# The last layer's expert results added to two sets of rows, summed on VectorE and stored

## The chip, the cores and the metric

One core of one Trainium2 chip runs the whole program. The metric is the device time of one execution in microseconds. Three runs of the kernel before took 1962.43, 1966.29 and 1978.75 us; the median, 1966.29 us, is the time before.

## The reference, cut to what matters

Four layers run over T = 2048 tokens of D = 256 floats. Each layer is a small attention-like step and then a mixture of experts: a shared expert (not in layer 1) and the best 2 of 8 experts for each token, weighted by a gate. The last layer's second half is, in short:

```python
weights = zeros_like(router_probs).at[arange(T)[:, None], topk_idx].add(topk_probs)
shared_out = gelu(flat @ sw1 + sb1) @ sw2 + sb2
h1 = gelu(einsum('td,edh->teh', flat, rw1) + rb1)
expert_out = einsum('teh,ehd->ted', h1, rw2) + rb2
x = x + tanh(g_ffn[3]) * (shared_out + einsum('ted,te->td', expert_out, weights))
```

Here D = 256, the hidden size of this layer is 512 and `flat` is the layer-normed x. All is float32. The result of the program is x after this line.

## The kernel before, in words

**Slots.** Only the chosen expert of a token is computed. The 4096 (token, expert) pairs are sorted by expert into slots, padded so that each tile of 128 slots (a slot tile) belongs to one expert. There are SLOT_TILES = 39 of them in each layer. `idx` holds for each slot the token's row number, or one of 128 pad rows behind the T real ones; `gate` holds the weight. Both are made on VectorE in `slots` (L1597 to L1603).

**Rows in DRAM.** `xn_rows` holds the normed tokens, `y_rows` (4992 rows of 1 KB) the sum. The x of a token with the shared expert's part is stored to row `token` of `y_rows` first (SyncE, L330; counted by `xb_stored`). Then each slot tile's result is added to the same array.

**One slot tile in the last layer**, by engine. GpSimd gathers 128 rows of `xn_rows` into an x buffer (`gather`, L491 to L496). TensorE turns them (`take`, L947), multiplies up into 512 hidden columns (`upward`, L566, 8 matmuls that the trace records as 16), ScalarE applies Gelu with the bias (L1013, 4 instructions), TensorE multiplies down (L580, 8 records), VectorE adds the expert's bias (L1629), multiplies by the gate (L1631) and so writes one of NB[3] = 4 y buffers (`ysl`: two in `tiles`, two in `misc`). GpSimd then issues an indirect DMA with an add that goes from the y buffer to the 128 rows of `y_rows` (`scatter`, L498 to L505). VectorE also copies each tile's up weights (L1613) and the turned x (L1608).

**What orders it.** GpSimd issues in the order gather(j + 5), scatter(j). Two slots of one token can lie in different tiles, and a DMA add reads, adds and writes, so scatter j waits until scatter j - 1 has landed: the semaphore `added` counts 16 for each landed scatter, and L502 waits for 16 x (tiles so far). The same count tells VectorE when a y buffer is free (L1627). At the start of the next layer SyncE waits for all scatters and reads `y_rows` into X (L294 to L296, four DMAs of 512 KB, helper L271).

**The end.** After the last scatter of the last layer SyncE waits for `added` to be complete (L351) and copies the 2048 real rows of `y_rows` to `out` in four DMAs from DRAM to DRAM (L353), and waits for them.

**GpSimd at a layer's start.** After the last scatter of layer 1 its next work is layer 2's small reciprocal-root steps (`rstd_a`, L391 to L395), which wait for VectorE's statistics of X.

Of the kernel before, what the change touches and what calls it, by code (L numbers as in the profile page):

```python
# [7 lines left out]
F32 = mybir.dt.float32  # L8
I32 = mybir.dt.int32
U32 = mybir.dt.uint32  # L10
# [3 lines left out]
P = 128  # L14
# [4 lines left out]
T = B * S  # L19
NT = T // P  # L20
# [6 lines left out]
SLOT_TILES = T * TOPK // P + E - 1  # L27
ROWS = SLOT_TILES * P
# [5 lines left out]
LAYERS = 4  # L34
# [15 lines left out]
CH = 8  # L50

ROWS_ALL = T + P


def bass_flamingo_moe_kernel(nc, a, out, xn_tokens, xn_rows, y_rows):
    with ExitStack() as ctx:
        def sb(name, shape, dt=F32):
            return ctx.enter_context(nc.sbuf_tensor(name, shape, dt))

        def sem(name):  # L60
            return ctx.enter_context(nc.semaphore(name))

        def sems(name, n=2):
            return [sem(f"{name}{k}") for k in range(n)]

        X = sb("X", [P, NT, D])
        W = sb("W", [P, max(WSLOTS[l] * WSIZE[l] for l in range(LAYERS))])
        arena = sb("arena", [P, 4 * 1024])
# [30 lines left out]
        zb = sb("zb", [P, 2 * P], mybir.dt.bfloat16)  # L99
# [16 lines left out]
        ybuf = tiles[:, 2 * D:4 * D].rearrange("p (u n) -> p u n", u=2)  # L116
        XT = arena[:, :].rearrange("p (i k t n) -> p i k t n", i=NP, k=DK, t=2)
        XF = X[:, :, :].rearrange("p i d -> p (i d)")
        qkvo = arena[:, 2048:4096].rearrange("p (w k n) -> p w k n", w=4, k=DK)
        qT = arena[:, 0:512].rearrange("p (u c n) -> p u c n", u=2, c=DK)  # L120

# [42 lines left out]
        t1, t3 = E * WSIZE[2], Q0[3] + 7616  # L164
        W3x = W[:, t3 + 4096:t3 + 5120].rearrange("p (w k n) -> p w k n", w=2, k=DK)
        rowB = W[:, t3 + 5120:t3 + 5632].rearrange("p (b n) -> p b n", b=B)
        b3row = W[:, t3 + 5632:t3 + 5888]
        w1 = [[arena[:, 0:2048]] * 2, [W[:, t1 + 2048 * u:t1 + 2048 * (u + 1)] for u in range(2)],
              [arena[:, 0:2048]] * 2, [W[:, t3 + 1024 * u:t3 + 1024 * (u + 1)] for u in range(2)]]
        hT = [misc[:, 0:2048].rearrange("p (u n) -> p u n", u=2), XF[:, 0:1024].rearrange("p (u n) -> p u n", u=2),  # L170
              misc[:, 0:2048].rearrange("p (u n) -> p u n", u=2), misc[:, 0:1024].rearrange("p (u n) -> p u n", u=2)]
        half = XF[:, 1024:2048].rearrange("p (u n) -> p u n", u=2)
        b2b = [None, None, XF[:, 0:E * D], W[:, t3 + 2048:t3 + 2048 + E * D]]
        b2s = misc[:, 2048:2304]
# [8 lines left out]
        ysl = [ybuf[:, 0, :], ybuf[:, 1, :], misc[:, 1536:1792], misc[:, 1792:2048]]  # L183
# [9 lines left out]
        x_in, ctx_in, w_shared, w_in = sems("x_in", NT // 4), sem("ctx_in"), sem("w_shared"), sem("w_in")  # L193
# [23 lines left out]
        xs_in, et_done, exT_ready = sems("xs_in", 4), sem("et_done"), sem("exT_ready")  # L217
        w1_ready, u_done, half_ready, hT_ready = sem("w1_ready"), sem("u_done"), sem("half_ready"), sem("hT_ready")
        d_done, y_ready, y_sum = sem("d_done"), sem("y_ready"), sem("y_sum")
        xb_stored, added = sem("xb_stored"), sem("added")  # L220
        out_stored = sem("out_stored")
        v_step = [sem(f"v_step{l}") for l in range(LAYERS)]
        mx1, route, simset, gate_in, vready = sem("mx1"), sem("route"), sem("simset"), sem("gate_in"), sem("vready")
        last_keys = sem("last_keys")
# [1 line left out]
        def wait(eng, s, value):  # L226

            if value > 0:
                eng.wait_ge(s, value)

        class Steps:
# [4 lines left out]
            def then(self, ins):  # L236
                self.mark(ins)
                self.eng.wait_ge(self.s, self.count)
# [24 lines left out]
        NB = [2, 2, 2, 4]  # L263
# [5 lines left out]
        def _(sp):  # L269
# [78 lines left out]
                    sp.wait_ge(xb_stored, 16 * NT * (l + 1))  # L348
                    sp.dma_start(b2b[2], a["b2_2"][0:E * D].partition_broadcast(P)).then_inc(b2_in, 16)

            sp.wait_ge(added, 16 * SLOT_TILES * LAYERS)  # L351
            for k in range(4):
                sp.dma_start(out[k * T // 4:(k + 1) * T // 4, :], y_rows[k * T // 4:(k + 1) * T // 4, :]).then_inc(out_stored, 16)  # L353
            sp.wait_ge(out_stored, 16 * 4)

        @block.gpsimd
        def _(pool):
# [29 lines left out]
            st.then(pool.memset(misc[:, 0:D], 0.0))  # L387
            pool.dma_start(xn_rows[T:ROWS_ALL, :], misc[:, 0:D]).then_inc(pad_in, 16)
            pool.dma_start(y_rows[T:ROWS_ALL, :], misc[:, 0:D]).then_inc(pad_in, 16)

            def rstd_a(l, n, at, w):  # L391

                pool.wait_ge(sa_ready, C0[l] + n + 1)
                st.then(pool.tensor_scalar(VT[:, at:at + w], MV[:, at:at + w, 1], 1e-5, None, ALU.add))
                pool.tensor_tensor(RSTD[:, at:at + w], VT[:, at:at + w], mhalf[:, 0:w], ALU.pow).then_inc(ra_ready, 1)  # L395
# [11 lines left out]
            for l in range(LAYERS):  # L407
# [9 lines left out]
                if l == 1:  # L417
# [52 lines left out]
                            normg(i - 1)  # L470
                    normg(NT - 1)
                if l == 2:
                    def reduce(b):
                        pool.wait_ge(red_ready, b + 1)
                        pool.partition_all_reduce(small[:, 6 + b:7 + b], small[:, 4 + b:5 + b], P,
                                                  bass.bass_isa.ReduceOp.max).then_inc(red_done, 1)
                    rstd_a(2, 0, 0, 2)
                    rstd_a(2, 1, 2, 2)
                    for s in range(NP + 5):
                        if s + 2 < NP:  # L480
                            rstd_a(2, s + 2, 2 * (s + 2), 2)
                        if s % NPB == 0 and 0 < s <= NP:
                            reduce(s // NPB - 1)
                        if s >= 5:
                            rstd_g(2, s - 5, 2 * (s - 5), 2)
                        if 0 < s <= NP:
                            pool.wait_ge(x_half, s)
                            pool.tensor_tensor(X[:, 2 * s - 2:2 * s, :], X[:, 2 * s - 2:2 * s, :],
                                               qvrow.unsqueeze(1).to_broadcast([P, 2, D]), ALU.add).then_inc(qv_done, 1)

                def gather(j):  # L491
                    u = j % NB[l]

                    wait(pool, et_done, SLOT_TILES * l + j - NB[l] + 1 if j >= NB[l] else 0)
                    pool.indirect_dma_start(xsl[u], None, xn_rows[0:ROWS_ALL, :],  # L495
                                            bass.IndirectOffsetOnAxis(ap=idx[:, j:j + 1].bitcast(U32), axis=0)).then_inc(xs_in[u], 16)  # L496

                def scatter(j):  # L498
                    u = j % NB[l]
                    pool.wait_ge(y_ready, E0[l] + NS[l] + j + 1)  # L500

                    wait(pool, added, 16 * (SLOT_TILES * l + j))  # L502
                    pool.indirect_dma_start(y_rows[0:ROWS_ALL, :],  # L503
                                            bass.IndirectOffsetOnAxis(ap=idx[:, j:j + 1].bitcast(U32), axis=0),
                                            ysl[u], None, compute_op=ALU.add).then_inc(added, 16)  # L505
# [8 lines left out]
                for j in range(NB[l] + 1):  # L514
                    gather(j)
                pool.wait_ge(xb_stored, 16 * NT * (l + 1))
                for j in range(SLOT_TILES):
                    if j + NB[l] + 1 < SLOT_TILES:
                        gather(j + NB[l] + 1)
                    scatter(j)  # L520
# [622 lines left out]
        def _(v):  # L1143
            for l in range(LAYERS):
                stp = Steps(v, v_step[l])
                then = stp.then
                tgx, tgf = tg[:, l:l + 1], tg[:, LAYERS + l:LAYERS + l + 1]
                n, e0, ns, up = ETILES[l], E0[l], NS[l], UP[l]
# [51 lines left out]
                if l == 0:  # L1200
# [11 lines left out]
                    for s in range(NP + 2):  # L1212
# [8 lines left out]
                        if 0 < s <= NP:  # L1221
                            p = s - 1
# [6 lines left out]
                            for t in range(2):  # L1229
                                i = 2 * p + t  # L1230
# [4 lines left out]
                if l == 1:  # L1235
# [85 lines left out]
                    for i in range(NT):  # L1321
                        u = i % 2
# [28 lines left out]
                if l == 2:  # L1351
# [44 lines left out]
                    for s in range(NP + 6):  # L1396
# [25 lines left out]
                        if 0 < s <= NP:  # L1422
                            p = s - 1
# [4 lines left out]
                        if 5 <= s < NP + 5:  # L1428
                            p = s - 5
# [7 lines left out]
                        if s >= 7:  # L1437
                            p = s - 7
# [5 lines left out]
                if l == 3:  # L1444
# [16 lines left out]
                    for s in range(NP + 1):  # L1461
# [8 lines left out]
                        if s < NP:  # L1470
                            v.wait_ge(o_done, NP + NT + s + 1)
                            for t in range(2):
                                i = 2 * s + t
# [14 lines left out]
                if l == 2:  # L1488
                    p = NP - 1
# [107 lines left out]
                def slots():  # L1597
                    v.wait_ge(inv_done, l + 1)
                    tok, pad = ps[7][:, 256:256 + SLOT_TILES], R[:, 832:832 + SLOT_TILES]
                    then(v.tensor_scalar(pad, tok, 0.0, pads[:, 0:1], ALU.is_equal, ALU.mult))  # L1600
                    stp.mark(v.scalar_tensor_tensor(idx[:, :], tok, -1.0, pad, ALU.add, ALU.add))
                    then(v.tensor_copy(gate[:, :], ps[7][:, 256 + SLOT_TILES:256 + 2 * SLOT_TILES]))
                    v.engine_nop().then_inc(idx_ready, 1)  # L1603

# [15 lines left out]
                def slot_rows(j):  # L1620
                    y = ysl[j % NB[l]]
                    acc = ps[4 + 2 * bank_set(l, ns + j)][:, 0:D]
                    if l >= 2:
                        e = v.value_load(etab[0:1, j:j + 1], min_val=0, max_val=E - 1)
                    wait(v, d_done, e0 + ns + j + 1)

                    wait(v, added, 16 * (SLOT_TILES * l + j - NB[l] + 1) if j >= NB[l] else 0)  # L1627
                    if l >= 2:
                        then(v.tensor_tensor(y, acc, b2b[l][:, bass.ds(e * D, D)], ALU.add))  # L1629
                        acc = y  # L1630
                    v.tensor_scalar(y, acc, gate[:, j:j + 1], None, ALU.mult).then_inc(y_ready, 1)  # L1631
# [36 lines left out]
                for j in range(SLOT_TILES):  # L1668
# [5 lines left out]
                        hidden(j + 1)  # L1674
                    slot_rows(j)
                v.wait_ge(y_ready, e0 + n)


# [67 lines left out]
```

## Time and profile before

| | |
|---|---|
| runs, us | 1962.43, 1966.29, 1978.75 |
| the profiled execution, its own time | 1970.35 us |
| its span, first to last instruction | 1968.6 us |
| TensorE busy, granted clock | 1765.5 us (90%), 0.933 |
| GpSimd busy | 648.2 us (33%) |
| last layer, slot tiles: first and last scatter issued | 1774.9 us, 1955.5 us |

The profile counts time from the span's start. PE is TensorE, PEld its weight loads, ACT is ScalarE, DVE is VectorE, POOL is GpSimd, SP is SyncE. A Q behind an engine's name is its sequencer. An indirect DMA's time on POOL is only the making of its descriptors; the transfer is the DMA's own.

### The profile page before, as it was taken

What the parts mean: (1) busy time and instruction counts of PE and PEld (TensorE: products, weight loads), DVE (VectorE), ACT (ScalarE), POOL (GpSimd) and SP (SyncE); (2) the same over time, 40 slices, a digit from 0 to 9 for tenths busy, and PEclk for the clock granted to TensorE, in tenths of its full rate; (3) what the DMA queues carried; (4) which work ended last, traced back from release to release, by engine and by line L of the source; (5) the groups of instructions that cost most, each with busy time, mean ns of one, the idle gap of its engine ahead of it and who ended that gap; (6) DMA issues with size and microseconds to landing.
All of it is one profiled execution on the core that took longest, in us unless ns stands there. A gap on an engine that the chain in (4) does not pass through costs nothing.

```text
span 1968.6 us, 31716 instructions
## 1 busy us (share of the span) xinstructions
PE 1765.5 (90%) x11324; PEld 1575.4 (80%) x11324; DVE 828.2 (42%) x1750; ACT 478.1 (24%) x1536; POOL 648.2 (33%) x643
## 2 busy tenths in 40 slices
PE   7999999999899995899978898979999978989883
PEld 4898899998677775799966687879999965879773
DVE  4341222223688875455543333513333333554431
ACT  2421111111555550011101112313233311313220
POOL 2000233333576661344641110003333331015553
PEclk9999999999899995899987789999999985989997
DMA  7032222222610001232235000332222235113333
GB/s 293 22 119 107 60 38 34 37 38 54 256 33 27 27 26 46 59 49 49 49 78 215 6 17 22 116 131 33 34 37 39 39 97 219 41 41 55 54 55 75
DMA packets 67175, 139.20 MB, mean 71 GB/s; under 512 B 9373, under 2 KB 55761, under 8 KB 62097
## 3 DMA queue, kind: packets, MB, share of 16 engines
q0 software_dynamic: 31584, 43.70, 13.2%
q1 hardware_dynamic: 35441, 93.48, 12.6%
q8 instruction: 97, 1.59, 0.3%
q14 instruction: 53, 0.43, 0.1%
HBM read 99.66 MB, written 39.58 MB: 71 GB/s over the span
## 4 chain that ended last, share of the span: by engine, by line
PE 79%; DMA 7%; DVE 6%; issue 4%; ACT 2%; POOL 1%; SPq 1%; POOLq 0%; DVEq 0%; ACTq 0%
PE ps L566 30%; PE ps L580 25%; DMA y_rows<-tiles,idx 3%; PE ps L700 3%; PE ps L671 2%; PE ps L938 2%; PE ps L947 2%; PE ps L686 1%; DMA W<-in_w 1%; DMA y_rows<-misc,idx 1%; PE ps L531 1%; PE ps L907 1%; PE ps L546 1%; DVE W L1297 1%; DVE xn L1266 1%
## 5 line engine op out<-in xcount | busy, mean ns | idle before, releaser
L580 PE MATMUL ps<-W,misc 128*128 (+1 forms) x2200 | 506.9, 382 | 26.8 <-ACT misc L1013 13.4
L580 PEld LDWEIGHTS ps<-W,misc 128*128 128x128 f32 x2200 | 406.8, 191 | 83.6 <-issue 20.5
L503 POOL DMA_INDIRECT y_rows<-tiles,idx x137 | 230.9, 1686 | 499.9 <-DVE tiles L1631 449.5
L566 PEld LDWEIGHTS ps<-xT,arena 128*128 128x128 f32 x2496 | 297.4, 196 | 24.5 <-issue 20.7
L566 PE MATMUL ps<-xT,arena 128*128 128x128 f32 x2496 | 298.3, 279 | 19.3 <-issue 11.7
L1013 ACT ACTIVATE misc<-ps,b1T 128x128 f32<-128x128 f32 x660 | 182.3, 378 | 503.4 <-PE ps L566 503.3
L495 POOL DMA_INDIRECT tiles<-xn_rows,idx x137 | 138.1, 1008 | 333.6 <-DVEq L1603 232.8
L566 PEld LDWEIGHTS ps<-xT,W 128*128 128x128 f32 x1872 | 224.8, 195 | 8.2 <-issue 4.5
L566 PE MATMUL ps<-xT,W 128*128 128x128 f32 x1872 | 225.7, 278 | 3.3 <-issue 3.1
L1613 DVE COPY arena<-W 128x2048 f32 x78 | 102.9, 1320 | 234.8 <-PE ps L566 226.3
L566 PEld LDWEIGHTS ps<-arena,W 128*128 128x128 f32 x1280 | 152.7, 197 | 5.3 <-issue 3.9
L566 PE MATMUL ps<-arena,W 128*128 128x128 f32 x1280 | 155.6, 281 | 1.4 <-issue 1.4
L999 ACT ACTIVATE misc<-ps 128x512 f32<-128x512 f32 x110 | 59.7, 595 | 341.8 <-PE ps L566 341.8
L1608 DVE COPY xT<-ps 128x256 f32<-128x256 f32 x156 | 65.3, 418 | 112.6 <-PE ps L947 96.5
L1059 ACT ACTIVATE W<-W,negm 128x154 f32<-128x154 f32 x256 | 104.5, 413 | 5.1 <-DVE negm L1290 5.1
L437 POOL TENSOR_TENSOR W<-W,misc 128x1024 f32<-128x1024 f32 x32 | 70.0, 2188 | 80.3 <-ACT W L1059 79.3
L1613 DVE COPY W<-W 128x2048 f32 (+1 forms) x78 | 76.4, 980 | 25.5 <-issue 25.3
L1631 DVE TENSOR_SCALAR tiles<-ps,gate 128x256 f32<-128x256 f32 x78 | 37.7, 484 | 108.8 <-PE ps L580 102.5
L671 PE MATMUL ps<-W,arena 128*128 128x462 f32 (+1 forms) x192 | 74.0, 523 | 0.3 <-ACT arena L1051 0.3
L580 PE MATMUL ps<-W,X 128*128 x312 | 73.7, 380 | 0.0
L700 PEld LDWEIGHTS ps<-tiles,W 128*128 128x128 f32 x512 | 62.6, 196 | 10.3 <-DVE W L1297 9.8
L700 PE MATMUL ps<-tiles,W 128*128 128x16 f32 x512 | 63.9, 262 | 5.9 <-DVE W L1297 5.9
(263 smaller groups left out, 1944.9 us busy)
## 6 DMA issues: line engine op xcount, KB each, us to landing
W<-in_w SPq DMA_DIRECT2D x18, 2048.0 KB, 14.9
W<-in_w SPq DMA_DIRECT2D x8, 1536.0 KB, 17.6
W<-in_w SPq DMA_DIRECT2D x9, 1024.0 KB, 17.6
y_rows<-X SPq DMA_DIRECT2D x64, 128.0 KB, 1.7
xn_rows<-W SPq DMA_DIRECT2D x24, 256.0 KB, 2.1
X<-y_rows SPq DMA_DIRECT2D x12, 512.0 KB, 6.0
tiles<-xn_rows,idx POOLq DMA_INDIRECT x137
y_rows<-tiles,idx POOLq DMA_INDIRECT x137, 3.8
```

The lines of the kernel that those rows point to most:

```text
L437: m = pool.tensor_tensor(dst, PR[:, u, c * HC:(c + 1) * HC, k0:k1], side[:, u, k0:k1].unsqueeze(1).to_broadcast([P, HC, k1 - k0]), ALU.mult)
L495: pool.indirect_dma_start(xsl[u], None, xn_rows[0:ROWS_ALL, :], bass.IndirectOffsetOnAxis(ap=idx[:, j:j + 1].bitcast(U32), axis=0)).then_i ...
L503: pool.indirect_dma_start(y_rows[0:ROWS_ALL, :], bass.IndirectOffsetOnAxis(ap=idx[:, j:j + 1].bitcast(U32), axis=0), ysl[u], None, compute ...
L566: m = pe.matmul(ps[2 * u + c // 4][:, c % 4 * P:(c % 4 + 1) * P], W[:, E * WSIZE[l] + at:E * WSIZE[l] + at + P] if i < ns else w1[l][(i - ...
L580: m = pe.matmul(ps[4 + 2 * bank_set(l, i)][:, 0:D], hT[l][:, i % 2, c * P:(c + 1) * P], W[:, bass.ds(e * WSIZE[l] + (DK * up + c * D), D)] ...
L671: pe.matmul(ps[2 + g][:, 0:n * S2], qT[:, i % 2, c, :], KBD[:, c, i // NTB, 3 * g:3 * g + n, :].rearrange("p h s -> p (h s)"), start=True, ...
L700: m = pe.matmul(ps[7][:, at:at + w], PT[:, g, j * P:(j + 1) * P], Vh[:, b, 0, at:at + w], start=False, stop=False)
L999: m = act.activation(hT[0][:, h, k * 512:(k + 1) * 512], ps[2 * u + k][:, :], ACT.Silu)
L1013: m = act.activation(hT[l][:, h, c * P:(c + 1) * P], ps[2 * u + c // 4][:, c % 4 * P:(c % 4 + 1) * P], ACT.Relu if l == 2 else ACT.Gelu, b ...
L1059: m = act.activation(PR[:, u, hh, :], PR[:, u, hh, :], ACT.Exp, bias=negm[:, u, hh:hh + 1], accum_out=rs[:, u, hh:hh + 1])
L1608: v.tensor_copy(xT[:, j % 2, :, :].rearrange("p k n -> p (k n)"), ps[5][:, 0:D]).then_inc(exT_ready, 1)
L1613: v.tensor_copy(w1[l][j % 2][:, 0:DK * up], W[:, bass.ds(e * WSIZE[l], DK * up)]).then_inc(w1_ready, 1)
```

## The change

In layer 3 the slot tiles with an even number add to rows 0 to 2175 of `y_rows` as before; those with an odd number add to a second set that begins at row ROWS_ODD = 2432. Each set has its own semaphore, so a scatter waits for the one two tiles earlier. The second set is filled with zeros by one GpSimd DMA at the start of layer 2. At the end SyncE reads both sets into SBUF (X, and `odd` in `arena`), VectorE adds them in four parts and SyncE stores each part to `out`.

```diff
+ROWS_ODD = ROWS // 2 - ROWS // 2 % P
...
+        odd = arena[:, :].rearrange("p (i d) -> p i d", i=NT)
...
+        idx_odd = W[:, t3 + 5888:t3 + 5888 + SLOT_TILES].bitcast(I32)
...
-            sp.wait_ge(added, 16 * SLOT_TILES * LAYERS)
-            for k in range(4):
-                sp.dma_start(out[k * T // 4:(k + 1) * T // 4, :], y_rows[k * T // 4:(k + 1) * T // 4, :]).then_inc(out_stored, 16)
+            sp.wait_ge(added, 16 * (SLOT_TILES * 3 + (SLOT_TILES + 1) // 2))
+            for k in range(NT // 4):
+                x_rows(k, y_rows)
+            sp.wait_ge(added_odd, 16 * (SLOT_TILES // 2))
+            for k in range(NT // 4):
+                sp.dma_start(odd[:, 4 * k:4 * k + 4, :], y_rows[ROWS_ODD + 4 * k * P:ROWS_ODD + (4 * k + 4) * P, :]
+                             .rearrange("(i p) d -> p i d", p=P)).then_inc(odd_in[k], 16)
+            for k in range(NT // 4):
+                sp.wait_ge(sum_ready, k + 1)
+                sp.dma_start(out[4 * k * P:(4 * k + 4) * P, :].rearrange("(i p) d -> p i d", p=P),
+                             X[:, 4 * k:4 * k + 4, :]).then_inc(out_stored, 16)
...
                 if l == 2:
+                    pool.dma_start(y_rows[ROWS_ODD:ROWS_ODD + ROWS_ALL, :].rearrange("(p i) (h n) -> p (i h) n", p=P, h=2),
+                                   zb[:, :].bitcast(F32).unsqueeze(1).to_broadcast([P, 2 * (NT + 1), P])).then_inc(odd_zero, 16)
...
                 def scatter(j):
                     u = j % NB[l]
                     pool.wait_ge(y_ready, E0[l] + NS[l] + j + 1)
-
-                    wait(pool, added, 16 * (SLOT_TILES * l + j))
+                    if l == 3 and j % 2:
+                        wait(pool, added_odd, 16 * (j // 2))
+                        pool.indirect_dma_start(y_rows[0:ROWS_ODD + ROWS_ALL, :],
+                                                bass.IndirectOffsetOnAxis(ap=idx_odd[:, j:j + 1].bitcast(U32), axis=0),
+                                                ysl[u], None, compute_op=ALU.add).then_inc(added_odd, 16)
+                        return
+
+                    wait(pool, added, 16 * (SLOT_TILES * l + (j // 2 if l == 3 else j)))
...
                 pool.wait_ge(xb_stored, 16 * NT * (l + 1))
+                if l == 3:
+                    pool.wait_ge(odd_zero, 16)
...
                     stp.mark(v.scalar_tensor_tensor(idx[:, :], tok, -1.0, pad, ALU.add, ALU.add))
+                    if l == 3:
+                        stp.mark(v.scalar_tensor_tensor(idx_odd, tok, float(ROWS_ODD - 1), pad, ALU.add, ALU.add))
...
-                    wait(v, added, 16 * (SLOT_TILES * l + j - NB[l] + 1) if j >= NB[l] else 0)
+                    if l < 3:
+                        wait(v, added, 16 * (SLOT_TILES * l + j - 1) if j > 1 else 0)
+                    elif j >= NB[3]:
+                        v.wait_ge(added_odd if j % 2 else added, 16 * (SLOT_TILES * 3 * (1 - j % 2) + (j - NB[3]) // 2 + 1))
...
+            for k in range(NT // 4):
+                v.wait_ge(x_in[k], 16 * (LAYERS + 1))
+                v.wait_ge(odd_in[k], 16)
+                v.tensor_tensor(X[:, 4 * k:4 * k + 4, :], X[:, 4 * k:4 * k + 4, :], odd[:, 4 * k:4 * k + 4, :],
+                                ALU.add).then_inc(sum_ready, 1)
```

## Rows read from the trace of the kernel before

**Rows 1.** The page, chain that ended last over the whole span, by engine.

```profile
PE 79%; DMA 7%; DVE 6%; issue 4%; ACT 2%; POOL 1%; SPq 1%; POOLq 0%; DVEq 0%; ACTq 0%
```

**Rows 2.** The chain from 1774 us on: start, duration, what; one undisturbed tile.

```profile
1775.60 1.73 PE ps L580 x8
1777.33 1.78 PE ps L566 x16
1779.12 0.22 PE ps L947 x2
1779.34 1.73 PE ps L580 x8
```

**Rows 3.** The chain later in the same stage: two scatters in a row.

```profile
1897.60 0.72 issue
1898.32 3.72 DMA y_rows<-misc,idx
1902.08 0.73 issue
1902.81 4.11 DMA y_rows<-misc,idx
```

**Rows 4.** Line L503 from 1774 to 1960 us: durations, who waited, landing.

```profile
L503 POOL DMA_INDIRECT y_rows<-tiles,idx x20: 1552/1670/2047, 1774.9 to 1951.2; - x20
L503 POOL DMA_INDIRECT y_rows<-misc,idx x19: 1552/1588/2002, 1784.0 to 1955.5; - x19
...
  POOL y_rows L503: 56.8, 28
...
DMA to landing us min/median/max: 3.6/3.9/5.2
```

**Rows 5.** Timeline of POOL: start, duration, line, idle before, releaser.

```profile
1893.28 1.59 POOL L503 DMA_INDIRECT y_rows<-tiles,idx  x1 [2.09 <-issue]
1895.17 0.99 POOL L495 DMA_INDIRECT misc<-xn_rows,idx  x1 [0.30 <-issue]
```

**Rows 6.** Timeline early in the stage: a gated result, its scatter, ScalarE's part.

```profile
1774.23 0.35 DVE L1631 TENSOR_SCALAR tiles<-tiles,gate 128x256 f32<-128x256 f32 x1
1774.86 1.62 POOL L503 DMA_INDIRECT y_rows<-tiles,idx  x1 [5.00 <-DVE tiles L1631]
...
1775.52 1.14 ACT L1013 ACTIVATE misc<-ps,b1T 128x128 f32<-128x128 f32 x4 [2.75 <-PE ps L566]
```

**Rows 7.** Two stretches of the stage: length, busy per engine, PEclk, DMA share, GB/s.

```profile
1774.00:1811.00 37.00, 37.00 (x260) 34.95 (x259) 18.85 (x40) 11.51 (x40) 21.49 (x16) 1.00 0.35 56
1811.00:1955.00 144.00, 113.28 (x708) 97.39 (x706) 51.84 (x110) 30.89 (x108) 75.57 (x55) 0.97 0.33 52
```

**Rows 8.** Timeline of the end: the last scatter and SyncE's four copies.

```profile
1955.50 1.55 POOL L503 DMA_INDIRECT y_rows<-misc,idx  x1 [2.76 <-DMA y_rows<-tiles,idx]
1959.22 2.52 SPq L353 DMA_DIRECT2D out_x<-y_rows  x4
```

**Rows 9.** Line L271, the reads of y_rows into X: landing of all sixteen.

```profile
DMA to landing us min/median/max: 3.9/6.0/7.4
```

**Rows 10.** Windows during layer 2's read of y_rows, columns as in rows 7.

```profile
1029.40:1031.40 2.00, 0.00 (x0) 0.00 (x0) 1.88 (x8) 0.00 (x0) 0.74 (x2) 0.50 1.05 337
```

**Rows 11.** The page, DMA issues: count, KB each, median us to landing.

```profile
y_rows<-X SPq DMA_DIRECT2D x64, 128.0 KB, 1.7
xn_rows<-W SPq DMA_DIRECT2D x24, 256.0 KB, 2.1
```

**Rows 12.** Groups on DVE by shape: count, busy us, mean ns, idle before.

```profile
L1590 DVE TENSOR_TENSOR W<-count,W 128x1024 f32<-128x1024 f32 x16 | 18.5, 1221 | 0.1
L1601 DVE SCALAR_TENSOR_TENSOR idx<-ps,W 128x39 int32<-128x39 f32 x4 | 0.8, 199 | 0.1
```

**Rows 13.** The chain at the start of layer 2: start, duration, what.

```profile
1028.19 7.58 DMA b1T<-in_b
1035.78 0.02 issue
1035.80 0.61 ACT W L1092
```

**Rows 14.** Timeline at the start of layer 2, POOL and PE.

```profile
1021.47 1.55 POOL L503 DMA_INDIRECT y_rows<-tiles,idx  x1 [2.89 <-DMA y_rows<-tiles,idx]
...
1030.57 0.23 POOL L394 TENSOR_SCALAR VT<-MV 128x2 f32<-128x2 f32 x1 [7.55 <-DVE MV L1159]
...
1032.65 1.09 PE L531 MATMUL ps<-ident,W 128*128 128x128 f32 x4 [4.16 <-DVE W L1169]
```

**Rows 15.** Timeline of POOL in layer 1: two direct DMAs in a row.

```profile
544.14 0.62 POOL L422 DMA_DIRECT2D misc<-in_mask  x1
544.76 0.57 POOL L423 DMA_DIRECT2D misc<-in_side  x1
```

More of the change, by code:

```diff
@@ L219, in bass_flamingo_moe_kernel @@
         d_done, y_ready, y_sum = sem("d_done"), sem("y_ready"), sem("y_sum")
-        xb_stored, added = sem("xb_stored"), sem("added")
-        out_stored = sem("out_stored")
+        xb_stored, added, added_odd, odd_zero = sem("xb_stored"), sem("added"), sem("added_odd"), sem("odd_zero")
+        out_stored, odd_in, sum_ready = sem("out_stored"), sems("odd_in", NT // 4), sem("sum_ready")
         v_step = [sem(f"v_step{l}") for l in range(LAYERS)]
```

## The prediction

> **What bounds the kernel now.** I read the page's chain first: over the whole span it runs through TensorE [rows 1]. That average hides the stage that the change is made in, so I asked for the chain of the last layer's slot tiles alone. Up to about 1811 us it is TensorE only: one tile is 1.78 us up, 0.22 us turning and 1.73 us down, a period of 3.73 us [rows 2]. After that, with the four y buffers full, the same chain goes from scatter to scatter: about 3.7 to 4.1 us from a scatter's start to its landing, then 0.73 us until GpSimd starts the next [rows 3]. The 39 scatters start between 1774.86 and 1955.50 us, so one comes every (1955.50 - 1774.86)/38 = 4.75 us [rows 6, 8]. GpSimd waited for an earlier scatter 28 times, 56.8 us in all [rows 4]. The two stretches show the same from TensorE's side: fully busy for 37 us at a granted clock of 1.00, then 113 of 144 us at 0.97 [rows 7]. So this stage is bound by the landing of one serial chain of scatters, and TensorE, at 3.73 us a tile, stands right behind it.
>
> **The stage with two chains.** With a scatter waiting for the one two tiles back, one chain gives a tile every (3.9 + 0.73)/2 = 2.3 us [rows 3, 4]. What is late next? TensorE at 3.73 us. GpSimd is closer than it looks: per tile it spends some 1.63 us on the scatter (medians 1.67 and 1.59), 0.30 us, 0.99 us on the gather and again about 0.3 us, 3.2 us together [rows 4, 5]. ScalarE's four Gelus take 1.14 us of each 3.73 [rows 6], VectorE was busy 18.85 of 37 us at TensorE's pace [rows 7]. So I take 3.73 us. In the trace the first result is ready at 1774.58 and its scatter starts 0.28 us later [rows 6]. Tile j's downward part then ends at 1773.60 + 3.73 j; of the last two tiles I take off the missing turning and upward parts (2 x 0.22 + 1.78 us), so tile 38's ends at 1773.60 + 38 x 3.73 - 2.2 = 1913.1. VectorE adds about 1.0 us as for tile 0. At the end scatter 37 is in GpSimd's way: it starts at about 1912.7, lasts 1.6, and scatter 38 starts at about 1914.6 instead of 1955.50 [rows 8]: -40.9 us. With two scatters in flight I let the last land 0.3 us later: -40.6. VectorE's waits for a y buffer go: the scatter four tiles back started nearly 15 us before. The clock stays at the level that rows 7 show for the fully busy stretch.
>
> The bounds: a period of 3.7 us can't be beaten, so no more than 42 us. From the other side, if every scatter took GpSimd its longest, 2.05 us, and the gap before a scatter stayed at 0.7 us, its cycle would be 2.05 + 0.30 + 0.99 + 0.73 = 4.07 us [rows 3 to 5], 38 x 0.34 = 13 us less gain: 28 us.
>
> The durations of the scatters differ by 0.5 us [rows 4], and the longer ones lie beside VectorE's copies of float32 weights. The Trainium skill (SBUF — State Buffer, section on two separate sides) says that such a copy locks GpSimd out of the port over which it writes descriptors, and that a DMA from GpSimd then seems blocked. By that rule alone a faster pace makes GpSimd the bound; it is the second rival below.
>
> **The tail.** Now: SyncE issues at 1959.22 and the span ends at 1968.6, 9.4 us [rows 8]. The last tile, 38, is even, so both reads start only after the last scatter. From the same moment, t0: the reads of 512 KB take 0.5 us each to issue and land after 3.9 to 7.4 us [rows 9], so that the fourth lands at about 1.5 + 7.4 = 8.9. The second four queue behind them at the 337 GB/s at which layer 2 reads the same rows with its engines fully busy [rows 10]: 2.1 MB / 337 GB/s = 6.2 us, the last at 15.1. VectorE's add of 128x1024 takes about 1.2 us (a two-source operation of this shape took 1221 ns), and an unhindered 512 KB store about 2.9 us, stretched from 1.7 us for 128 KB and 2.1 us for 256 KB [rows 11, 12]. That path ends at 15.1 + 0.2 + 1.2 + 0.2 + 2.9 = 19.6. But all 6.3 MB go through the same 16 engines: 6.3/337 = 18.7 us, from 1.3 us after the issue, and 0.5 us for the last landing: 20.5. I take 20.5, and 1.6 us from landing to the span's end, so 22.1 against 9.4: +12.7 us. Bounds: +10 if stores overlap reads, +15 if they slow each other.
>
> **The zero fill.** At the start of layer 2 GpSimd issues one DMA of 128 x 34 = 4352 pieces of 512 bytes, 2.2 MB. No such DMA is in the trace. Its price has two sides. On GpSimd: direct DMAs of 128 pieces follow each other by 0.57 to 0.62 us [rows 15]. If that were all fixed cost, the fill holds GpSimd some 1 us; if all of it grew with the pieces, 34 x 0.57 = 19.4 us. GpSimd is idle for 7.55 us there, from 1023.02 to 1030.57 [rows 14], and behind it another 2.1 us are free: TensorE's first transposes end at 1033.7, but ScalarE starts only at 1035.80 when a bias has landed [rows 13, 14]. So up to 9.4 us of GpSimd cost nothing, and 19.4 us cost 10. On the DMA engines: that bias load queues behind 2.1 MB of reads, and 2.2 MB of writes that share the engines with it push it back by up to 2.2/337 = 6.5 us, which ScalarE waits out in full. Both delays run side by side, and the later counts: fast making of descriptors means full contention (about 5 to 6 us), slow making means little contention but a late GpSimd. I take 5 us, with 0 and 10 as ends. The waits for `odd_zero` in layer 3 come 700 us later and cost nothing. For the making of descriptors the Trainium skill (DMA: Bandwidth & Descriptors, section on one DMA of the GpSimd path) holds that many descriptors can be made before their cost shows. By that rule the fill is near 1 us on GpSimd and its price is the contention, which is inside the ends above.
>
> **The rest.** `idx_odd` adds one VectorE operation of 0.2 us [rows 12] before the counts are released: +0.2. The second wait per scatter stands on GpSimd behind one that ends later anyway. Layers 0 to 2 keep their waits.
>
> **Sum.** -40.6 + 12.7 + 5 + 0.2 = -22.7 us. The profiled execution took 1970.35 us, which gives 1947.6; the median of the runs is 4.1 us lower, 1966.29, so I predict 1943.6, say 1944 us. A measurement of this kernel can tell about 1% (19.7 us) from no change; the forecast is only 3 us past that.
>
> **The rivals.**
> 1. *The fill holds GpSimd for its full 19.4 us.* For it: nothing shows that its DMAs have a large fixed part. Against: GpSimd's indirect DMAs, with addresses to look up, cost 0.99 us at the same count, so not all can be per piece at one rate. Layer 2 starts 10 us late: 1943.6 + 5 = 1949. Chance 0.12.
> 2. *GpSimd paces the tiles.* At the 4.07 us worked out above the stage gains 28 instead of 41 us: 1957. For it: the gap of 0.7 us after a landed scatter. Against: the first scatter started 0.28 us after its result, and that gap is what remains when the landing is old. Chance 0.08.
> 3. *Two scatters don't overlap.* Both go through the one queue of GpSimd. If the second transfer's reads and writes wait until the first has landed, the stage keeps its 4.75 us and nothing is gained, while tail and fill cost 17.9 us: 1984, slower. It decides against the change from a period of 4.75 - 17.9/38 = 4.28 us on. For it: no two scatters are ever in flight in the trace before. Against: gathers fly beside scatters on that queue, with the DMA engines only a third busy [rows 7]. Chance 0.10.
>
> **How the numbers follow.** The forecast, TensorE paces the stage, has 0.70; with its fill and tail between their ends it passes 1% in three quarters of it (0.53) and stays within in the rest (0.17). Rival 1 lies just within 1% (0.09, and 0.03 beyond), rival 2 within (0.07, 0.01 beyond), rival 3 is slower (0.10). Faster 0.57, same 0.33, slower 0.10. The range: best case -42 + 10 + 0.2 = -32, 1934; I allow 2 us for the runs: 1932. Upward it takes in rivals 1 and 2 and ends at 1962; rival 3 is left out.
>
> **What would show it.** Right: scatters start every 3.73 us to the end, the chain of that stage holds TensorE and no scatter, the last starts at about 1914 plus the fill's delay, and from SyncE's first read to the end it is 22 us. Layer 2's first ScalarE instruction comes about 5 us late. Wrong: landings of 5 us and more with waits for scatters (rival 3); GpSimd without idle time (rival 2); its first step of layer 2 behind a fill of 19 us (rival 1); or a tail far from 22 us.

## The result, and the profile after

The kernel before took 1975.41 us (median of 20 runs, 1960 to 1988), the changed kernel 1951.16 us (20 runs, 1931 to 1970). The ratio is 0.9876, with a 95% interval of 0.985 to 0.9903: 24.3 us faster where 22.7 were forecast; the interval, 19.2 to 29.6 us, reaches from just under 1% to 1.5%. The forecast time of 1944 us was counted from the median of three runs, 1966.29; the median of 20 runs of the kernel before is 9 us above that, and the time after is 7 us above the forecast. The changed kernel's profiled execution took 1950.85 us with a span of 1948.7 us.

The page's chain of the changed kernel, by engine, to set against [rows 1]:

```profile
PE 84%; DVE 6%; DMA 4%; issue 3%; ACT 2%; SPq 1%; POOL 0%; DVEq 0%; POOLq 0%; ACTq 0%
```

DMA fell from 7 to 4%, and TensorE took its place. The waits in the slot tiles of the last layer (1784 to 1925 us), engine and line that waited, releaser, us in total, times, longest:

```profile
POOL y_rows L525 <- DVE tiles L1660: 14.0, 10, 5.0
POOL y_rows L519 <- DVE misc L1660: 8.3, 9, 1.5
POOL y_rows L519 <- DVE tiles L1660: 7.9, 8, 2.0
...
POOL y_rows L525 <- DVE misc L1660: 5.1, 6, 0.9
POOL y_rows L525 <- DMA y_rows<-tiles,W: 4.0, 3, 2.3
POOL y_rows L519 <- DMA y_rows<-tiles,idx: 1.7, 2, 0.9
```

L519 is the scatter to the second set, L525 the one to the first, L1660 VectorE's gate. Where 28 scatters had waited 56.8 us for an earlier one [rows 4], 5 waits, 5.7 us, are now put down to one. Each of the five names a scatter to the other set, for which the code doesn't wait; each of these scatters starts within 0.5 us of the end of VectorE's multiply by the gate (0.28 us is the least), and four of the waits last the 0.8 to 0.9 us of their neighbours. So all of them wait for their data, and none for its own chain. Two windows of the stage, columns as in [rows 7]:

```profile
1784.00:1820.00 36.00, 36.00 (x255) 34.04 (x254) 18.50 (x40) 11.19 (x40) 24.71 (x19) 1.00 0.40 67
1820.00:1924.00 104.00, 103.26 (x713) 96.98 (x711) 50.55 (x110) 31.20 (x110) 68.31 (x53) 1.00 0.42 67
```

TensorE is busy to the end of the stage, at a granted clock of 1.00. The end, from the timeline:

```profile
1919.27 1.55 POOL L525 DMA_INDIRECT y_rows<-tiles,idx  x1 [2.18 <-DVE tiles L1660]
1922.78 1.55 POOL L519 DMA_INDIRECT y_rows<-tiles,W  x1 [1.96 <-DVE tiles L1660]
...
1924.64 1.55 POOL L525 DMA_INDIRECT y_rows<-misc,idx  x1 [0.30 <-issue]
1928.50 2.02 SPq L275 DMA_DIRECT2D X<-y_rows  x4
1930.56 5.34 SPq L361 DMA_DIRECT2D arena<-y_rows  x4
1938.76 1.23 DVE L1709 TENSOR_TENSOR X<-X,arena 128x1024 f32<-128x1024 f32 x1 [14.54 <-DMA arena<-y_rows]
1940.02 4.74 SPq L365 DMA_DIRECT2D out_x<-X  x4
```

The last scatter starts 0.30 us after GpSimd has issued scatter 37, as forecast. SyncE starts at 1928.50, against 1959.22 before [rows 8], but the tail now lasts 20.2 us in place of 9.4. The start of layer 2 [rows 13, 14] after the change:

```profile
1027.16 1.85 POOL L486 DMA_DIRECT2D y_rows<-zb  x1
1029.41 6.84 SPq L275 DMA_DIRECT2D X<-y_rows  x4
...
1036.29 2.18 SPq L302 DMA_DIRECT2D misc<-in_b  x1
1038.51 0.43 SPq L303 DMA_DIRECT2D b1T<-in_b  x1
...
1045.84 0.60 ACT L1116 ACTIVATE W<-ps 128x512 f32<-128x512 f32 x1 [26.61 <-DMA b1T<-in_b]
```

The fill holds GpSimd for 1.85 us only, but from SyncE's first read to ScalarE's first instruction it takes 16.43 us in place of 10.44 (1025.36 to 1035.80 before).

**A table of stages.** Single executions differ in stages that are the same program in both kernels, so I cut every profile at the same events and compare stage by stage. Times in us; "read" is SyncE's first read of `y_rows` for that layer, "W" its first weight load after the router of layer 2.

```
                       read 1     read 2    ScalarE    read 3     first to   last scatter
                       to read 2  to ScalarE to W      to first   last       to the end
                                                        scatter   scatter
before                 538.0      10.4      202.9      161.4      180.6      13.1
fill only              555.6      16.5      199.6      160.6      180.9      13.4
one chain              541.4      16.1      197.1      169.5      181.8      25.9
changed                545.9      16.4      202.8      161.3      139.7      24.1
changed, 2nd           541.6      16.5      203.0      161.3      139.7      24.0
changed, 3rd           555.2      16.3      193.9      163.0      139.7      25.2
odd set first          551.9      16.0      197.1      161.2      139.7      22.9
tail in 4 KB           551.8      16.2      193.8      169.5      139.7      22.2
fill moved             538.2      10.3      202.6      161.0      139.7      25.3
three edits            553.2      10.8      201.6      159.9      139.7      21.1
three edits, 2nd       552.8      10.1      202.2      161.1      139.7      20.8
light before           542.6      10.3      202.8      159.8      177.8      13.1
light after            541.7      16.1      197.0      158.5      124.7      25.0
fill in 1 KB           542.1      16.0      211.5      163.2      139.7      24.1
```

Each row is one profiled execution. Two columns vary though no edit touches their stage: the first by 18 us, and the fourth, where "one chain" and "tail in 4 KB" are 8 us longer than most, at a granted clock of 0.76 over that stretch in place of 0.79 to 0.81. The slot tiles in the fifth repeat to 0.1 us.

### The profile page after: what moved, and what is told of

It is laid out like the page before. It is cut to its first block, busy times and chain, and to the rows that moved or that the text cites. A ratio compares the mean times of both kernels' runs of the same rounds, so it can differ in the third digit from the quotient of the medians.

```text
span 1948.7 us, 31732 instructions
## 1 busy us (share of the span) xinstructions
PE 1760.2 (90%) x11324; PEld 1578.4 (81%) x11324; DVE 832.7 (43%) x1755; ACT 478.1 (25%) x1536; POOL 643.5 (33%) x644
## 4 chain that ended last, share of the span: by engine, by line
PE 84%; DVE 6%; DMA 4%; issue 3%; ACT 2%; SPq 1%; POOL 0%; DVEq 0%; POOLq 0%; ACTq 0%
PE ps L590 32%; PE ps L604 27%; PE ps L724 3%; PE ps L695 3%; PE ps L962 2%; PE ps L971 2%; PE ps L710 2%; DMA W<-in_w 1%; PE ps L555 1%; PE ps L931 1%; PE ps L570 1%; PE ps L760 1%; PE ps L874 1%; PE ps L886 1%; DVE W L1321 1%
## 5 line engine op out<-in xcount | busy, mean ns | idle before, releaser
L525 POOL DMA_INDIRECT y_rows<-tiles,idx x127 | 210.0, 1654 | 475.2 <-DVE tiles L1660 466.5
L590 PEld LDWEIGHTS ps<-xT,arena 128*128 128x128 f32 x2496 | 295.2, 194 | 24.7 <-issue 20.8
L1660 DVE TENSOR_SCALAR tiles<-ps,gate 128x256 f32<-128x256 f32 x78 | 37.7, 484 | 108.9 <-PE ps L604 103.9
```

The source lines that it names most:

```text
L525: pool.indirect_dma_start(y_rows[0:ROWS_ALL, :], bass.IndirectOffsetOnAxis(ap=idx[:, j:j + 1].bitcast(U32), axis=0), ysl[u], None, compute ...
L590: m = pe.matmul(ps[2 * u + c // 4][:, c % 4 * P:(c % 4 + 1) * P], W[:, E * WSIZE[l] + at:E * WSIZE[l] + at + P] if i < ns else w1[l][(i - ...
```

## The experiments

**Theory:** the stage gains 41 us because the serial chain of scatters left the path and TensorE paces it; the tail gives back 11 to 12 us; the fill delays layer 2 by 6 us, through the DMA engines. **Rivals:** the stage's gain has another source; GpSimd is held by the fill; scatters don't overlap and the new pace of 3.73 us only just escapes that.

**One chain.** Fill and tail kept (the tail still reads and adds both sets), all tiles added to the first set:

```diff
-            sp.wait_ge(added, 16 * (SLOT_TILES * 3 + (SLOT_TILES + 1) // 2))
+            sp.wait_ge(added, 16 * SLOT_TILES * LAYERS)
...
-            sp.wait_ge(added_odd, 16 * (SLOT_TILES // 2))
...
-                    if l == 3 and j % 2:
+                    if False:
...
-                    wait(pool, added, 16 * (SLOT_TILES * l + (j // 2 if l == 3 else j)))
+                    wait(pool, added, 16 * (SLOT_TILES * l + j))
```

VectorE's wait for a free y buffer is that of the kernel before again.

> The changed kernel with its fill and its tail, but all 39 slot tiles of the last layer add to the first set, each behind the one before. Theory (the gain is the serial chain of scatters taken off the path): the stage from first to last scatter goes back from 139.7 to about 180 us (4.7 us a tile), while fill and tail keep their prices of +6 and +11 us, so about 17 us slower than the kernel before (ratio 1.008). Rival (the gain came from the changed waits of VectorE or from the moved stage, not from the chain): the stage stays well below 180 us.

Measured: ratio 1.005 [1.0011, 1.0089], slower than before. The stage is 181.8 us again (4.78 us a tile). Its waits:

```profile
POOL y_rows L524 <- DMA y_rows<-tiles,idx: 28.0, 13, 3.3
POOL y_rows L524 <- DMA y_rows<-misc,idx: 20.3, 11, 3.0
```

24 scatters wait 48.3 us for the one before. All of the gain is the second chain. What stands around the stage costs some 10 us by the whole times (2 to 18), where 17 were expected.

**What stands behind TensorE.** Both kernels with three of the four downward matmuls of each slot tile of the last layer left out. They leave three quarters of the hidden columns out of the result and are read for their times only, from one execution each:

```diff
-                    for c in range(nh):
+                    nc_ = 1 if l == 3 and i >= ns else nh
+                    for c in range(nc_):
...
-                                      start=(c == 0), stop=(c == nh - 1))
+                                      start=(c == 0), stop=(c == nc_ - 1))
```

> The kernel before with the same three of four downward matmuls left out in the last layer's slot tiles. If the single chain of scatters is the bound, nothing is gained in the stage: 4.6 to 4.7 us a tile, some 178 us from first to last scatter. If TensorE had a share in the 4.75 us, the stage shortens well below that.

> The changed kernel, but of each slot tile's 4 downward matmuls in the last layer only the first is done (its hidden columns 128 to 511 don't reach the output), which takes 3/4 of 1.73 us off TensorE: 2.4 us a tile. It asks what stands behind TensorE. If two chains of scatters really fly side by side, a tile takes what GpSimd needs, about 3.2 us, or what else is next; if the second transfer had to wait for the first, no less than about 3.9 us between scatters would be seen (3.73 us hardly tests it, since a scatter lands 3.8 us after its start).

Measured: with one chain 177.8 us, 4.68 us a tile, where TensorE's full load gave 4.75, so TensorE had next to no share in the old pace. With two chains 124.7 us, 3.28 us a tile. The timeline of POOL in the second:

```profile
1851.08 0.99 POOL L511 DMA_INDIRECT tiles<-xn_rows,idx  x1 [0.30 <-PE ps L972]
1852.37 1.84 POOL L519 DMA_INDIRECT y_rows<-misc,W  x1 [0.30 <-issue]
1854.52 0.99 POOL L511 DMA_INDIRECT tiles<-xn_rows,idx  x1 [0.30 <-PE ps L972]
1855.82 1.96 POOL L525 DMA_INDIRECT y_rows<-tiles,idx  x1 [0.30 <-issue]
```

GpSimd has no idle time here but the 0.30 us ahead of each instruction: scatter 1.6 to 2.0, gather 0.99, twice 0.30. That is the 3.2 us of the prediction, and the next bound. Scatters land after a median of 3.9 us, as with one chain. With starts 3.28 us apart each is issued some 0.6 us before the one ahead of it has landed, and that makes neither of them later, so the slow pace that the third rival gives is excluded. The expectation asked more of this run than it can show. In those 0.6 us GpSimd is still making the second scatter's descriptors (1.6 to 2.0 us), so transfers that take turns could keep this pace too; whether two of them move data side by side is not shown.

**The fill alone, and the fill elsewhere.** First the fill added to the kernel before, nothing else; then the changed kernel with the fill in layer 1, where SyncE issues it behind the loads of `Wqv` (this edit; GpSimd's fill in layer 2 goes):

```diff
+                    sp.dma_start(y_rows[ROWS_ODD:ROWS_ODD + ROWS_ALL, :].rearrange("(p i) (h n) -> p (i h) n", p=P, h=2),
+                                 zb[:, :].bitcast(F32).unsqueeze(1).to_broadcast([P, 2 * (NT + 1), P])).then_inc(odd_zero, 16)
```

> The kernel before with nothing but the zero fill added at the start of layer 2 (the filled rows are then not used). Theory (the fill's 2.2 MB take their turn on the DMA engines ahead of the reads that layer 2 starts with): from SyncE's first read of y_rows to ScalarE's first instruction of layer 2 it takes 16.4 us in place of 10.4, GpSimd itself is held under 2 us, and the whole is 6 us slower (ratio 1.003, near the limit of what three rounds show). Rival (GpSimd is held by making 4352 descriptors): GpSimd's first step of layer 2 waits for the fill and not for VectorE.

> The changed kernel with its zero fill issued by SyncE in the middle of layer 1 (behind the loads of Wqv, bqv and nw), where the DMA engines are about a tenth busy. Theory: the start of layer 2 takes 10.4 us again from the first read to ScalarE, layer 1's slot tiles keep their pace of 5.5 us, and the time is 6 us below the changed kernel, 30 us below before (ratio 0.985). Rival (the fill's delay is hidden later or is chance): no gain over the changed kernel, ratio 0.988.

Measured: read to ScalarE 16.5 us with the fill alone, 10.3 us with it moved. So the 6 us there are the fill's. The whole times, as ratios to before, don't show them clearly: 1.0007 [0.9965, 1.0048] and 0.9854 [0.9786, 0.9921], the second from four runs. The timeline of the kernel with the moved fill:

```profile
789.41 0.71 SPq L351 DMA_DIRECT2D y_rows<-zb  x1
```

SyncE spends 0.71 us on it, and layer 1's slot tiles don't notice: from their first scatter (811.4 us) to the read of layer 2 (1023.67) it is 212.3 us, as before (813.1 to 1025.36).

**Bytes or pieces.** The fill in 1 KB pieces from a zeroed part of `misc`, one execution:

```diff
-                    pool.dma_start(y_rows[ROWS_ODD:ROWS_ODD + ROWS_ALL, :].rearrange("(p i) (h n) -> p (i h) n", p=P, h=2),
-                                   zb[:, :].bitcast(F32).unsqueeze(1).to_broadcast([P, 2 * (NT + 1), P])).then_inc(odd_zero, 16)
+                    st.then(pool.memset(misc[:, 0:D], 0.0))
+                    pool.dma_start(y_rows[ROWS_ODD:ROWS_ODD + ROWS_ALL, :].rearrange("(p i) n -> p i n", p=P),
+                                   misc[:, 0:D].unsqueeze(1).to_broadcast([P, NT + 1, D])).then_inc(odd_zero, 16)
...
+                        if s == 7:
+                            act.wait_ge(odd_zero, 16)
```

> The changed kernel, its fill in 2176 pieces of 1 KB from a zeroed part of misc in place of 4352 pieces of 512 bytes (ScalarE's first hidden step of layer 2 also waits for it). If the fill's price goes by bytes, the delay of layer 2's first ScalarE instruction stays at 6 us (16.4 us after the first read); if it goes by pieces, it falls to about half, 13.4 us. GpSimd's own 1.85 us for the fill fall if they go by pieces (one more memset of 0.3 us stands ahead of it).

Measured: 15.96 us from the read to ScalarE, against 15.97 to 16.5 with 512-byte pieces; GpSimd 1.37 us for half as many pieces, against 1.85. The order of two DMAs changed too:

```profile
1025.50 1.37 POOL L487 DMA_DIRECT2D y_rows<-misc  x1 [1.60 <-issue]
```

The fill's descriptors were made when the first read was being issued, not 2 us ahead of it, and that read landed nearly as early as without a fill (VectorE began 4.55 us after its issue, 4.1 before). The bias was issued 3.4 us after the first read, early, but took 12.6 us to land, so it still came 6 us late. This speaks for bytes as the price, but since the order changed with the size it doesn't prove it. In its whole time, 1957.95 us, another column stands out (211.5), for which see below.

**The tail.** Pieces of 4 KB, and the odd set first:

```diff
-                x_rows(k, y_rows)
+                sp.dma_start(X[:, 4 * k:4 * k + 4, :], y_rows[4 * k * P:(4 * k + 4) * P, :]
+                             .rearrange("(p i) d -> p i d", p=P)).then_inc(x_in[k], 16)
...
-                             .rearrange("(i p) d -> p i d", p=P)).then_inc(odd_in[k], 16)
+                             .rearrange("(p i) d -> p i d", p=P)).then_inc(odd_in[k], 16)
```

(and the same pattern in the stores); for the other, the block that waits for `added_odd` and reads the odd set stands ahead of the block for `added`.

> The changed kernel, but the final reads and stores give each partition four rows that lie one behind the other (pieces of 4 KB in place of 1 KB; the sum is elementwise, so any layout does). If the tail is bound by the DMA engines' work per piece, its 6.3 MB go at the 430 GB/s of the weight loads and not at 350: from the first read to the span's end 20.2 falls to about 17 us. If it is bound by latencies, it stays within 1 us of 20.2.

> The changed kernel, but SyncE reads the odd set first, which is complete one scatter earlier. Theory: the first read starts about 1.9 us earlier against the last scatter and the span's end comes 1.5 to 1.9 us earlier after the last scatter (24.1 us from its start to the end now). Rival: reads collide with the last scatter and delay its landing, so that nothing is gained.

Windows of the changed kernel (the last two in its stores), then of the one with 4 KB pieces, columns as in [rows 7]:

```profile
1934.50:1936.50 2.00, 0.00 (x0) 0.00 (x0) 0.00 (x0) 0.00 (x0) 0.00 (x0) 0.50 1.03 347
1936.50:1938.50 2.00, 0.00 (x0) 0.00 (x0) 0.00 (x0) 0.00 (x0) 0.00 (x0) 0.50 1.10 354
...
1942.50:1944.50 2.00, 0.00 (x0) 0.00 (x0) 1.70 (x2) 0.00 (x0) 0.00 (x0) 0.50 1.09 385
1944.50:1946.50 2.00, 0.00 (x0) 0.00 (x0) 0.00 (x0) 0.00 (x0) 0.00 (x0) 0.50 1.09 386
```

```profile
1940.50:1942.50 2.00, 0.00 (x0) 0.00 (x0) 0.00 (x0) 0.00 (x0) 0.00 (x0) 0.50 1.03 422
1942.50:1944.50 2.00, 0.00 (x0) 0.00 (x0) 0.25 (x1) 0.00 (x0) 0.00 (x0) 0.50 1.03 422
1944.50:1946.50 2.00, 0.00 (x0) 0.00 (x0) 1.98 (x2) 0.00 (x0) 0.00 (x0) 0.50 1.02 416
```

With the engines full in both, the 4 KB pieces move 414 to 422 GB/s, where 1 KB pieces move 328 to 354 in reads and 385 when only stores are left. From the first read to the end it is 18.5 us (1934.81 to 1953.3), where seven profiles with 1 KB pieces, both sets read in the old order, have 20.2 to 22.1: 2.5 us below their mean of 21.0, where 3.2 was expected. So bandwidth, and not latency, bounds most of the tail. The odd set first, in one execution, gives 22.9 us from the last scatter's start to the end, against 24.0 to 25.3 with the same pieces: 1.1 us or more, of the 1.5 to 1.9 expected. With the three edits together the last scatter lands 3.7 us after its start, as without reads beside it. The whole time of the kernel with 4 KB pieces is 0.9854 [0.982, 0.9888] of before.

**Three edits together** (fill moved, 4 KB, odd set first), twice, each time beside the changed kernel.

> The changed kernel with three edits together: fill from SyncE in layer 1, final reads and stores in pieces of 4 KB, odd set read first. From the single runs the parts are worth 6 us (start of layer 2), about 1.7 to 3.6 us (tail in 4 KB pieces) and 1.2 to 3 us (odd set first). Theory: they add up, since they lie in different places or on the same engines one behind the other, to 9 to 12 us below the changed kernel, 33 to 37 us below before (ratio 0.982). Rival: odd first gives nothing once the pieces are large, ratio 0.984 or above.

> The changed kernel as it is, on the same chip and in the same rounds as the one with three edits, so that the two can be set side by side: ratio to before 0.988, as in its first measurement.

> The kernel with three edits once more. Its first profile shows its parts where they were expected (layer 2 starts 5.6 us sooner, the end comes 2.9 us sooner after the last scatter), but its ratio, 0.9889 with an interval of 0.984 to 0.994, is not below that of the changed kernel, 0.9874. If the parts are real and nothing gives them back, both sets of runs together come out 9 us below the changed kernel, ratio near 0.983; if the moved fill or the reads cost something elsewhere, the ratio stays at 0.988.

> The changed kernel once more beside it, for the same comparison: ratio 0.987 to 0.988.

Measured: 0.9889 [0.9838, 0.994] against 0.9874 [0.9827, 0.992], then 0.9852 [0.9802, 0.9902] against 0.9856 [0.9809, 0.9903]. The means of the 12 runs of each are 1947.4 and 1946.9 us, with single runs up to 15 us away; the difference is uncertain by some 6 us. The expected 9 us are not there, though each edit does its work where it was put: 10.1 and 10.8 us at the start of layer 2, 21.1 and 20.8 us at the end. So I looked for what gives them back.

**What may give the fill's price back.** In the table the column from ScalarE to the weight load of layer 2 takes 201.6 to 202.9 us in all five profiles without a fill there. With the fill in 512-byte pieces it is 202.8 and 203.0 in two, but 193.8 to 199.6 in the other six. The first 40 and the next 60 us after ScalarE's start, before, in the first profile of the changed kernel, and in its third:

```profile
1035.80:1075.80 40.00, 34.36 (x128) 25.77 (x128) 14.68 (x43) 8.26 (x24) 6.61 (x8) 0.72 0.57 245
1075.80:1135.80 60.00, 48.68 (x231) 39.94 (x232) 22.68 (x65) 8.32 (x23) 11.73 (x17) 0.83 0.02 5
```

```profile
1045.84:1085.84 40.00, 34.40 (x128) 25.93 (x128) 14.46 (x41) 8.26 (x23) 6.62 (x8) 0.71 0.54 231
1085.84:1145.84 60.00, 49.60 (x219) 41.17 (x218) 22.24 (x64) 7.85 (x23) 10.93 (x17) 0.77 0.02 5
```

```profile
1052.63:1092.63 40.00, 32.98 (x148) 25.70 (x149) 16.03 (x47) 8.86 (x24) 8.50 (x10) 0.88 0.56 236
1092.63:1152.63 60.00, 50.57 (x251) 41.80 (x250) 26.21 (x73) 9.16 (x27) 10.27 (x16) 0.83 0.03 10
```

The work is the same, but TensorE's granted clock is 0.88 over the first 40 us in the third and 0.72 or 0.71 in the others; it has got 148 matmuls done in place of 128. The clock goes from 0.50 (1.2 GHz) to 1.00 (2.4 GHz) sooner, counted from ScalarE's start. The eight profiles have a mean of 198.0 us in that column, 4.4 us less than the five without the fill. The mean hides two outcomes. In five of the eight the clock rises some 10 us after ScalarE's start (granted clock 0.75 to 0.76 over the first 20 us), and the column is 193.8 to 197.1 us. In the other three (the first two profiles of the changed kernel and fill only) it rises only after some 22 us (0.50 over the first 20 us), as in all five without the fill, and the column is 202.8, 203.0 and 199.6 us.

If the fill brings the earlier clock about, some 4.4 of its 6 us come back on average, and moving it away gives up both. That would account for most of the missing gain of the three edits: 6 - 4.4 + 3 us leaves some 4 to 5 us, which the means of 12 runs can't tell from nothing. But this is an association over 13 profiles, not shown by an edit: other columns vary as much with no edit in their stage, and why five of eight late starts meet an earlier clock stays open. It goes the other way too: the profile with the 1 KB fill, left out of the mean, had 0.61 over the first 40 us and lost 9 us.

## Why the prediction was right, and where it was off

The mechanism came as forecast, and so did its size. What agrees by luck is part of the sum: the tail was put about 1 us too high and the fill's delay 1 us too low, and the two cancel.

**The bound now.** Right. The scatter chain set the pace (one chain with a light TensorE: still 4.68 us a tile), and TensorE was next.

**The stage.** Forecast -40.9 us from the first to the last scatter's start; measured 180.6 to 139.7, -40.9, in nine profiles within 0.1 us. All its terms held: 3.73 us a tile at full clock, the shorter last two tiles, and 0.30 us between the last two scatters. The allowance of 0.3 us for the last landing was 0.14 (3.86 against 3.72 us).

**GpSimd's share** (3.2 us a tile) was shown by taking TensorE's load away: 3.28. The rule of the Trainium skill (SBUF — State Buffer, section on two separate sides), that VectorE's float32 copies lock GpSimd out, shows at most as 1.9 to 2.1 us for a scatter in place of 1.55; it never made GpSimd the bound, since 0.5 us of each tile is free. Which copy matters shows in the timelines. In the kernel before, 17 scatters start while VectorE's 0.69 us copy of float32 weights runs, with a median of 1.80 us and up to 2.05; the other 22 take 1.55 to 1.67. At TensorE's pace the copy starts some 0.12 us after the scatter in 35 of 39 tiles, and these take 1.55 to 1.62 us; the one that starts inside a copy takes 2.07. So the faster pace made the scatters shorter, not longer.

**The tail.** Forecast 22.1 us from the first read, +12.7; measured 20.2 to 22.1 in seven profiles, with a mean of 21.0, which is +11.6. Mis-sized by 1.1 us on average and by up to 2: the term of 6.3 MB at 337 GB/s. The reads ran at 328 to 354 and the stores at 385.

**The fill.** Forecast +5 us with the bias load behind contended DMA engines as the way it acts; measured +6.0 at exactly that place. GpSimd was held 1.85 us, near the low end of 1 to 19.4, which falls with rival 1. Here the rule of the Trainium skill (DMA: Bandwidth & Descriptors, section on one DMA of the GpSimd path), many descriptors before their cost shows, agrees with the trace: 4352 pieces took GpSimd 1.85 us, 128 pieces 0.57 [rows 15]. What the prediction didn't reckon with is that the clock in the stage behind the delay may differ: there the column is 4.4 us shorter on average. Whether the fill brings that about, so that its net cost is 1.6 us, is not shown; the whole time of the kernel with the fill alone, +1.4 us with an interval of -7 to +9.5, fits both.

**The rest.** `idx_odd` is not visible (161.4 and 161.3 us from read 3 to the first scatter).

**The sum.** With the measured local prices it is -40.9 + 0.1 + 11.6 + 6.0, or -23.2 us; with 1.6 us for the fill it is -27.6. The runs give -24.3, with an interval of -19.2 to -29.6, and don't decide between the two. Rival 1 is excluded by the 1.85 us and rival 2 (GpSimd paces) by the 3.28 us of the light kernel. Of rival 3 the time is excluded (the stage fell to 3.73 us a tile, and to 3.28 in the light kernel), but not that the transfers themselves take turns: its step from there to the old 4.75 us doesn't hold, for 1.6 of the 3.9 us to a landing are GpSimd's making of descriptors, which with two chains goes on while the scatter ahead is still out.

Two figures of the prediction are off by a little, without weight: rival 2's time comes to 1966.3 - 28 + 17.9 = 1956 us, not 1957, and GpSimd's free time at the start of layer 2 to 7.55 + 2.1 = 9.6 us, not 9.4.

## What to carry to other kernels

When one chain of read-modify-write DMAs waits landing by landing, split its target in two and look what comes next: here the pace fell from 4.75 to 3.73 us a tile, which over 38 steps is 38.8 of the 40.9 us; the last two tiles, with no work on a next tile between, gave the rest. Count the price of the second target where it falls: zeroing it next to a stage's first loads delayed that stage by 6 us here, and joining it at the end is 6 MB in the open, where pieces of 4 KB moved a fifth faster than pieces of 1 KB in the reads and a tenth faster in the stores.

Cut the profiles of all kernels at the same events before believing a whole time. Here the runs of one kernel spread over 1.4 to 2% of its time, and three edits with 9 us of local gain showed none in 12 runs.

## What the runs showed of the hardware

- **The run-to-run spread sits in a few stages.** From the first read of layer 1 to its next (all before any edit but the moved fill) the same program took 538 to 556 us, at a granted clock over its first 305 us of 0.89 in the shortest and 0.85 in one of the longest. The slot tiles, with TensorE fully busy, repeat to 0.1 us.
- **SyncE's issue slows down when the DMA engines are full.** Four reads of 512 KB take 2.03 us to issue on quiet engines and 6.84 us behind the fill; in the tail the fifth to eighth took 5.34 us (0.68, 1.24 and 1.68 us for the first three). The delay of the bias load is partly this: it was issued 9.1 us after the first read in place of 2.8, and then took 7.3 us, 7.6 before. With the fill in 1 KB pieces the reads went out in 2.10 us, and the bias took 12.6 us instead.
- **A scatter with an add may be issued before the one ahead has landed at no cost.** At 3.28 us between starts the median landing is 3.9 us, as with one chain. This says nothing of transfers that overlap for longer.
